# One-hot page rows of the slot map: made on GpSimd beside VectorE's cell rows, with TensorE waiting for both

## The chip, the cores and the metric

The kernel runs on one core of a Trainium2 chip. The metric is the device time of one execution in microseconds (us), as the median of several runs. The engines are TensorE (PE; its weight loads are listed apart as PEld), VectorE (DVE), ScalarE (ACT), GpSimd (POOL) and SyncE (SP), which issues most of the DMAs.

## What is computed

Four blocks in a row act on x, 2048 tokens (32 x 64) of 512 channels: a linear attention against a context, a mixing of four streams with 50 Sinkhorn steps, a second linear attention, and a mixture of experts. The change lies in the last one:

```python
scores = sigmoid(x @ gate_w.T) + bias              # 16 experts
topk_w, topk_idx = top_k(scores, 4)                # 4 of them for each token
cw = sum(one_hot(topk_idx, 16) * (topk_w / topk_w.sum())[..., None], axis=1)
z = silu(einsum('th,eih->eti', x, Wg)) * einsum('th,eih->eti', x, Wu)
out = einsum('eti,ehi->th', z * cw.T[:, :, None], Wd)
out = out + silu(x @ Sg.T) * (x @ Su.T) @ Sd.T     # a shared expert for all tokens
x = x + tanh(g_ffn[1]) * out
```

## The kernel before

The last block computes each expert for its own tokens only. It needs a table that says which token lies in which slot of the experts' regions, and it makes that table on the chip.

**Routing.** The 2048 tokens are 16 tiles (`T`) of 128 rows, one token to a partition. For each tile VectorE normalises the rows (`norm`, line 1854), TensorE turns them (`turn`, 1618), ScalarE copies the high parts (`high`, 1797), VectorE makes the low parts (`low`, 1860), and TensorE makes the 16 logits (`narrow_logits` 1629, `logits` 1638). Four tiles make a group (`GROUP`), so there are four groups (`GROUPS`). For a group, VectorE chooses the four experts of each token (`choose`, lines 1872 to 1891), TensorE ranks the tokens within their experts (`ranks`, 1648 and 1649), and VectorE works out the slot of each of the four choices (`place`, lines 1902 to 1922). A slot is a page and a cell: slot = 128 * page + cell, with 256 pages (`PAGES`) and 128 cells.

**Slot map.** A group has 16 pairs m of a tile and a choice, so there are 64 pairs in all. `mark` makes three rows for each pair on VectorE: one page row, a one-hot of 128x256 in bf16 (`page_hot`, line 1931), and two cell rows, one-hots of 128x128 in bf16 that hold the token's partition number plus one and its tile number (`cell_hot`, line 1934). `invert` on TensorE (line 1657) waits for the three rows of a pair and adds up two products of them into one bank. In the end that bank holds the token of every slot. The rows stand in rings of 8 (`HOT`): row m may be written when the product of pair m - 8 is done (`inverse_done`; it also counts one product of zeros ahead of the first pair).

**Order of the work.** Each engine's program is written out by hand. VectorE marks the pairs of group 0 behind tile 8, those of group 1 behind tile 12, those of group 2 behind the last tile. The pairs of group 3 come in two halves of 8, between the first two tiles of the expert stage (n = 0 and n = 1). TensorE has `invert` at the same places: behind `turn(8)`, behind `turn(12)`, behind the last logits, and in two halves behind tiles n = 1 and n = 2 of the expert stage. What stands behind `invert` on TensorE (turns, logits, `gate_up`, line 1709) waits until the group's last product is issued. The first six tiles of the expert stage (`FRONT`) use the shared expert, whose weights are there. Then come `order_experts`, `values`, `tables` and `name_tokens` on VectorE (n = 2 to 5), at whose end `tables_ready` lets GpSimd gather the tokens of the first routed tiles.

**GpSimd.** In this block it makes seven iotas at the start (lines 1575 to 1581), and then waits for `tables_ready`. From there on it issues one gather (line 1592) and one scatter (line 1599) for each routed tile. Its earlier instructions, in the other blocks, are copies, casts and elementwise products and differences (lines 579 to 603, 1169, 1308, 1313).

**Expert stage.** It has 95 tiles: 16 of the shared expert and 79 routed ones. Each has `gate_up` (1709), `silu` on ScalarE (1825), the product with it on VectorE (2033), `turn_hidden` (1721), `down` (1738), and an evacuation.

Of the kernel before, what the change touches and what calls it, by code (L numbers as in the profile page):

```python
# [16 lines left out]
class Count:  # L17
# [26 lines left out]
    def link(self, instruction):  # L44
        self.mark(instruction)
        self.wait()


def flamingo_program(nc, x, ctx_kv, wq, wk, wv, wo, bo, rms_gain, gates, w24, base24, sig_gate, w_branch,
                     gate_w, bias, wgu, wd, consts, out):  # L50
    f32, f32r, i32 = mybir.dt.float32, mybir.dt.float32r, mybir.dt.int32
    ALU, ACT, AX = mybir.AluOpType, mybir.ActivationFunctionType, mybir.AxisListType.X
# [3 lines left out]
    T = ROWS // P  # L56
# [19 lines left out]
    TOPK = 4  # L76

    ctx = ExitStack()
    with ctx:
        def sb(name, shape, dt=f32):  # L80
            return ctx.enter_context(nc.sbuf_tensor(name, shape, dt))

        def sem(name):
            return ctx.enter_context(nc.semaphore(name))
# [81 lines left out]
        e1t_done = sem("e1t_done")  # L166
        e1t_copied = sem("e1t_copied")
# [10 lines left out]
        def at_least(engine, semaphore, value):  # L178

            if not isinstance(value, int) or value > 0:  # L180
                engine.wait_ge(semaphore, value)

        def rsqrt(own, v, y, a, b):

# [588 lines left out]
        class RowStats:  # L773


            def __init__(self, name, updated):
                self.updated = updated
                self.summed, self.aggregated = sem(name + "_summed"), sem(name + "_aggregated")
# [587 lines left out]
        GROUP = 4  # L1366
        GROUPS = T // GROUP
        PAGES = E * ROWS // P
        HOT = 8
# [52 lines left out]
        page = sb("page", [P, T, TOPK])  # L1422
        cell = sb("cell", [P, T, TOPK])
        pages_i = comb[:, 3, E * E:E * E + PAGES].bitcast(i32)
        pages = sb("pages", [P, PAGES], mybir.dt.bfloat16)
# [5 lines left out]
        page_hot = sb("page_hot", [P, HOT, PAGES], mybir.dt.bfloat16)  # L1431
# [33 lines left out]
        ring_loaded = [sem(f"ring_loaded{i}") for i in range(RING)]  # L1465
        xg_loaded = [sem(f"xg_loaded{i}") for i in range(4)]
        scattered = [sem(f"scattered{i}") for i in range(2)]
        sum_loaded = [sem(f"sum_loaded{i}") for i in range(4)]

        turn_bank, gu_bank, zt_bank, down_bank = psum[0:2], psum[2:4], psum[4:6], psum[6:8]  # L1470
# [40 lines left out]
        with nc.Block() as block:  # L1511
# [60 lines left out]
            @block.gpsimd  # L1572
            def _(pool):
                G = nc.gpsimd
                G.iota(lane_i[:, :], pattern=[[0, 1]], base=0, channel_multiplier=1).then_inc(lanes_made, 1)
                G.iota(column_i[:, :], pattern=[[1, P]], base=0, channel_multiplier=0).then_inc(lanes_made, 1)
                G.iota(region_i[:, :], pattern=[[ROWS, E]], base=0, channel_multiplier=0).then_inc(lanes_made, 1)
                G.iota(shared_rows[:, :], pattern=[[P, T]], base=0, channel_multiplier=1).then_inc(lanes_made, 1)
                G.iota(pages_i[:, :], pattern=[[1, PAGES]], base=0, channel_multiplier=0).then_inc(lanes_made, 1)
                G.iota(numbers_i[:, :, 0], pattern=[[0, T]], base=1, channel_multiplier=1).then_inc(lanes_made, 1)  # L1580
                G.iota(numbers_i[:, :, 1], pattern=[[1, T]], base=0, channel_multiplier=0).then_inc(lanes_made, 1)

                def gather(j):

                    if j >= 4:
                        pool.wait_ge(x_turned, j - 3)
                        pool.wait_ge(weighed, min(j - 3, ROUTED))
                    if j < ROUTED:
                        index = token_of[:, j:j + 1]
                    else:  # L1590
                        index = shared_rows[:, j - ROUTED + FRONT:j - ROUTED + FRONT + 1]
                    G.indirect_dma_start(xg[:, j % 4, :], None, normed,  # L1592
                                         bass.IndirectOffsetOnAxis(index, 0)).then_inc(xg_loaded[j % 4], 16)

                def scatter(a):

                    pool.wait_ge(evacuated, a + 1)
                    at_least(pool, scattered[a % 2], 16 * (a // 2))
                    G.indirect_dma_start(routed[a % 2], bass.IndirectOffsetOnAxis(row_to[:, a:a + 1], 0), out_sb[:, a % 3, :], None,  # L1599
                                         compute_op=ALU.add).then_inc(scattered[a % 2], 16)  # L1600

                pool.wait_ge(tables_ready, 1)
                pool.wait_ge(weights_stored, 16 * GROUPS)
                for i in range(STAGED):
                    pool.wait_ge(normed_stored[i], 16 * ((T - 1 - i) // STAGED + 1))
                for j in range(GATHERS):
                    gather(j)
                    if 0 <= j - 8 < ROUTED:
                        scatter(j - 8)

            @block.tensor
            def _(pe):
# [39 lines left out]
                def invert(first, last):  # L1652

                    for m in range(first, last):
                        pe.wait_ge(cells_hot, 3 * (m + 1))
                        for half in range(2):
                            last = nc.tensor.matmul(inverse_bank[:, 2 * P * half:2 * P * (half + 1)],  # L1657
                                                    page_hot[:, m % HOT, P * half:P * (half + 1)],
                                                    cell_hot[:, m % HOT, :, :].rearrange("p a b -> p (a b)"),
                                                    start=False, stop=(m == T * TOPK - 1 and half == 1))  # L1660
                        last.then_inc(inverse_done, 1)
# [184 lines left out]
            def _(dve):  # L1846
                V = nc.vector
# [50 lines left out]
                def place(g):  # L1898

                    ts, bank = slice(GROUP * g, GROUP * (g + 1)), rank_bank[g % 2]  # L1900
                    chosen = mask[:, ts, :]
                    own.link(V.tensor_tensor_scan(out=order[:, :, :].rearrange("p t e -> p (t e)"),
                                                  data0=restart[:, :, :].rearrange("p t e -> p (t e)"),
                                                  data1=chosen.rearrange("p t e -> p (t e)"), initial=0.0,
                                                  op0=ALU.mult, op1=ALU.add))
                    own.link(V.tensor_tensor(picked[:, :, :, :], over_k(order[:, :, :]),
                                             kth[:, :].unsqueeze(1).unsqueeze(3).broadcast_to([P, GROUP, TOPK, E]),
                                             ALU.is_equal))
                    own.link(V.tensor_tensor(pick[:, ts, :, :], picked[:, :, :, :], over_k(chosen), ALU.mult))
                    dve.wait_ge(rank_done, g + 1)  # L1910
                    for t in range(GROUP * g, GROUP * (g + 1)):
                        cols = slice((GROUP + t % GROUP) * E, (GROUP + t % GROUP + 1) * E)
                        own.link(V.tensor_tensor(prior[:, t + 1, :], prior[:, t, :], bank[:, cols], ALU.add))
                    own.link(V.tensor_tensor(rank[:, :, :], prior[:, ts, :],
                                             bank[:, 0:GROUP * E].rearrange("p (t e) -> p t e", e=E), ALU.add))
                    V.sem_inc(rank_read)
                    own.link(V.tensor_tensor(picked[:, :, :, :], pick[:, ts, :, :], over_k(rank[:, :, :]), ALU.mult))
                    own.link(V.reduce_sum(row_f[:, ts, :], picked[:, :, :, :], axis=AX))
                    own.link(V.tensor_copy(page_i[:, :, :], row_f[:, ts, :]))
                    own.link(V.tensor_scalar(page_i[:, :, :], page_i[:, :, :], 7, None, ALU.logical_shift_right))  # L1920
                    own.link(V.tensor_copy(page[:, ts, :], page_i[:, :, :]))
                    own.link(V.scalar_tensor_tensor(out=cell[:, ts, :], in0=page[:, ts, :], scalar=-float(P),
                                                    in1=row_f[:, ts, :], op0=ALU.mult, op1=ALU.add))

                def mark(first, last):

                    own.wait()
                    for m in range(first, last):
                        t, k = m // TOPK, m % TOPK
                        dve.wait_ge(inverse_done, max(1, m - HOT + 2))  # L1930
                        V.tensor_scalar(page_hot[:, m % HOT, :], pages[:, :], page[:, t, k:k + 1], None,  # L1931
                                        ALU.is_equal).then_inc(cells_hot, 1)
                        for i in range(2):
                            V.tensor_scalar(cell_hot[:, m % HOT, i, :], cells[:, :], cell[:, t, k:k + 1],  # L1934
                                            numbers[:, t, i:i + 1], ALU.is_equal, ALU.mult).then_inc(cells_hot, 1)
# [266 lines left out]
```

## Time and profile before

| what | value |
|---|---|
| median of 3 runs (lowest to highest) | 1572.24 us (1568.49 to 1573.57) |
| the profiled execution's own time | 1577.95 us |
| its span, first to last instruction | 1576.1 us |
| busy in the span: PE, DVE, ACT, POOL | 1217.6, 1021.4, 758.5, 773.8 us |
| mean granted TensorE clock | 0.867 of full speed |

The span is what the trace covers, and the rest of the execution's time (1.85 us) lies around it. A busy engine is not always the one that sets the end. Which engine does so differs from stage to stage, so times of a stage are read from stretches of the trace.

### The profile page before, as it was taken

How to read it: one execution, taken by the hardware profiler on the slowest of the kernel's cores; microseconds unless marked ns; L12 is line 12 of the kernel's file. 1: busy time of each engine (PE TensorE's matmuls, PEld its weight loads, DVE VectorE, ACT ScalarE, POOL GpSimd, SP SyncE). 2: the span in 40 equal slices, each digit the busy share in tenths (PEclk: the TensorE clock that was granted, in tenths of full speed). 3: DMA queues.
4: the chain of work that ended last, by engine and by line, in shares of the span. 5: the costliest groups of instructions: out<-in, count | busy, mean ns of one | idle time of the engine just before them, and what ended most of it. 6: DMA issues, size and time to landing. Idle time of an engine off the chain costs nothing. (4 is left out here: it accounts for less than half of the span.)

```text
span 1576.1 us, 30487 instructions
## 1 busy us (share of the span) xinstructions
PE 1217.6 (77%) x8230; PEld 940.0 (60%) x8231; DVE 1021.4 (65%) x2694; ACT 758.5 (48%) x1817; POOL 773.8 (49%) x832
## 2 busy tenths in 40 slices
PE   4789888899888855800059666687999999998997
PEld 3566666666666645800059533345787888776885
DVE  7877777777777638398977797887333333332338
ACT  4677777777777722377745222110233333333331
POOL 4798999998999940000046231001354554554440
PEclk9899999999999977555579776558899999999998
DMA  7344454554445430050000003104568698999977
GB/s 247 122 154 148 133 158 148 160 157 129 146 154 159 154 115 1 34 193 0 0 1 0 0 0 121 68 1 167 171 109 256 123 264 244 264 263 275 258 166 268
DMA packets 92026, 218.06 MB, mean 138 GB/s; under 512 B 15200, under 2 KB 15456, under 8 KB 87328
## 3 DMA queue, kind: packets, MB, share of 16 engines
q1 hardware_dynamic: 73440, 172.17, 31.9%
q0 software_dynamic: 18496, 44.78, 14.3%
q8 instruction: 45, 0.74, 0.2%
q14 instruction: 45, 0.37, 0.1%
HBM read 125.29 MB, written 91.62 MB: 138 GB/s over the span
## 5 line engine op out<-in xcount | busy, mean ns | idle before, releaser
L1592 POOL DMA_INDIRECT xg<-normed,token_of x79 | 77.6, 982 | 257.0 <-DVEq L2027 126.1
L2045 DVE TENSOR_TENSOR xt_lo<-bank,xt_hi 128x512 fp32r<-128x512 f32 x89 | 61.5, 691 | 174.7 <-ACT xt_hi L1843 174.7
L1599 POOL DMA_INDIRECT routed<-out_sb,comb x79 | 125.5, 1588 | 75.7 <-DMA routed<-out_sb,comb 54.6
L1709 PE MATMUL bank<-ring_hi,xt_hi 128*128 (+1 forms) x356 | 150.5, 423 | 15.3 <-SPq L1528 14.0
L662 DVE TENSOR_REDUCE nmax<-bank 128x1 f32<-128x512 f32 x128 | 88.2, 689 | 94.3 <-PE bank L416 94.1
L1709 PE MATMUL bank<-ring_hi,xt_lo 128*128 (+1 forms) x356 | 143.2, 402 | 0.0
L1709 PE MATMUL bank<-ring_lo,xt_hi 128*128 (+1 forms) x356 | 142.4, 400 | 0.0
L1825 ACT ACTIVATE silu<-bank 128x256 f32<-128x256 f32 x95 | 36.6, 385 | 210.7 <-PE bank L1709 210.6
L603 POOL TENSOR_TENSOR piece_lo<-piece,piece_hi 128x512 fp32r<-128x512 f32 x102 | 131.1, 1285 | 8.2
L589 POOL TENSOR_TENSOR pq_sb<-eq,rq 128x512 f32<-128x512 f32 x128 | 133.6, 1044 | 0.0
L1149 PE MATMUL bank<-pre,y 128*128 128x128 f32 x128 | 17.9, 285 | 142.0 <-DVE y L1208 142.0
L527 ACT ACTIVATE ek<-bank,nmax 128x512 f32<-128x512 f32 x128 | 88.0, 688 | 69.9 <-DVE nmax L662 68.4
L579 POOL TENSOR_TENSOR halves<-eq 128x256 f32<-128x256 f32 x128 | 99.7, 779 | 40.2 <-ACT eq L538 40.2
L2033 DVE TENSOR_TENSOR zs<-silu,bank 128x256 f32<-128x256 f32 x95 | 39.9, 420 | 114.5 <-ACT silu L1825 108.9
L1838 ACT ACTIVATE out_sb<-bank,slot_weight 128x512 f32<-128x512 f32 x79 | 54.4, 688 | 114.8 <-PE bank L1738 59.7
L408 PE MATMUL bank<-cst,ek 128*128 128x128 f32 x512 | 79.5, 279 | 29.6 <-ACT pT L533 23.2
L1149 PEld LDWEIGHTS bank<-pre,y 128*128 128x128 f32 x128 | 16.4, 200 | 142.1 <-DVE y L1208 142.1
L1169 POOL TENSOR_TENSOR pre<-cst,pp 128x512 f32<-128x512 f32 x16 | 16.8, 1051 | 164.1 <-SPq L1139 138.1
L408 PEld LDWEIGHTS bank<-cst,ek 128*128 128x128 f32 x512 | 61.8, 142 | 57.8 <-ACT ek L527 33.0
L516 ACT ACTIVATE ekT<-bank 128x512 f32<-128x512 f32 x128 | 76.0, 594 | 41.8 <-PE bank L408 39.8
L376 PE MATMUL bank<-ekT,ctxT 128*64 128x128 f32 x1024 | 85.5, 288 | 12.3 <-ACT g_sb L521 12.3
L601 POOL CAST piece_hi<-piece 128x512 fp32r<-128x512 f32 x102 | 81.5, 799 | 26.8 <-DMA piece<-in_wgu 24.8
(341 smaller groups left out, 3610.1 us busy)
## 6 DMA issues: line engine op xcount, KB each, us to landing
ring_hi<-w_hi SPq DMA_DIRECT2D x18, 1536.0 KB, 8.4
ring_lo<-w_lo SPq DMA_DIRECT2D x18, 1536.0 KB, 13.2
w_hi<-piece_hi SPq DMA_DIRECT2D x102, 256.0 KB, 2.1
w_lo<-piece_lo SPq DMA_DIRECT2D x102, 256.0 KB, 2.4
piece<-in_wgu SPq DMA_DIRECT2D x68, 256.0 KB, 3.6
piece<-in_wd SPq DMA_DIRECT2D x34, 256.0 KB, 3.0
routed<-zeros SPq DMA_DIRECT2D x34, 256.0 KB, 3.0
comb<-routed SPq DMA_DIRECT2D x32, 256.0 KB, 4.8
```

Of the source, the lines that this page charges most:

```text
L376: last = nc.tensor.matmul(pg[C * b:C * b + C, c * P:(c + 1) * P], ctxT[:, place, i, C * b:C * b + C], ekT[:, (2 * c + b) % 4, i, :], start ...
L408: last = nc.tensor.transpose(tr[:, i * P:(i + 1) * P], ek[:, (s - 1) % 2, i * P:(i + 1) * P], ident)
L516: nc.scalar.activation(ekT[:, (s - 1) % 4, :, :], tr[:, :].rearrange("p (i c) -> p i c", c=P), ACT.Copy).then_inc(ekT_ready, 1)
L527: nc.scalar.activation(ek[:, s % 2, :], pk[:, :], ACT.Exp, bias=nmax[:, s:s + 1], accum_out=sk[:, parity, s:s + 1]).then_inc(ek_ready, 1)
L579: nc.gpsimd.tensor_tensor(halves[:, :, :], e[:, :, 0:D // 2], e[:, :, D // 2:D], ALU.add).then_inc(half_summed, 1)
L589: nc.gpsimd.tensor_tensor(pq_sb[:, k, :].rearrange("p (h d) -> p h d", d=D), eq[:, k, :].rearrange("p (h d) -> p h d", d=D), rq[:, k, :].u ...
L601: nc.gpsimd.tensor_copy(piece_hi[:, c % 2, :], piece[:, c % 2, :]).then_inc(piece_high, 1)
L603: nc.gpsimd.tensor_tensor(piece_lo[:, c % 2, :], piece[:, c % 2, :], piece_hi[:, c % 2, :].bitcast(f32), ALU.subtract).then_inc(piece_spli ...
L662: nc.vector.tensor_reduce(nmax[:, s:s + 1], pk[:, :], AX, ALU.max, negate=True).then_inc(kmax_ready, 1)
L1592: G.indirect_dma_start(xg[:, j % 4, :], None, normed, bass.IndirectOffsetOnAxis(index, 0)).then_inc(xg_loaded[j % 4], 16)
L1599: G.indirect_dma_start(routed[a % 2], bass.IndirectOffsetOnAxis(row_to[:, a:a + 1], 0), out_sb[:, a % 3, :], None, compute_op=ALU.add).the ...
L1709: last = nc.tensor.matmul(gu_bank[n % 2][:, :].rearrange("p (r m i) -> p r m i", r=1, m=2), v[:, c, :], w[:, :, :, c, :], start=(c == 0 an ...
```

## The change

GpSimd gets a loop ahead of its wait for `tables_ready`. It makes all 64 page rows, group by group, when VectorE has announced the group's pages. VectorE keeps the two cell rows of each pair. TensorE waits, for each pair, for the count of page rows and for the count of cell rows. No semaphore is added: two that the first block has counted to 16 (`e1t_done`, `e1t_copied`) are used again, with 16 added to each value that is waited for (`Again`).

```diff
+class Again:
+    def __init__(self, semaphore, counted):
+        self.semaphore, self.counted = semaphore, counted
...
         def at_least(engine, semaphore, value):
             if not isinstance(value, int) or value > 0:
-                engine.wait_ge(semaphore, value)
+                if isinstance(semaphore, Again):
+                    engine.wait_ge(semaphore.semaphore, semaphore.counted + value)
+                else:
+                    engine.wait_ge(semaphore, value)
...
+        pages_found, pages_hot = Again(e1t_done, T), Again(e1t_copied, T)
...
@@ GpSimd, ahead of pool.wait_ge(tables_ready, 1) @@
+                for g in range(GROUPS):
+                    at_least(pool, pages_found, g + 1)
+                    for m in range(GROUP * TOPK * g, GROUP * TOPK * (g + 1)):
+                        t, k = m // TOPK, m % TOPK
+                        pool.wait_ge(inverse_done, max(1, m - HOT + 2))
+                        G.tensor_scalar(page_hot[:, m % HOT, :], pages[:, :], page[:, t, k:k + 1], None,
+                                        ALU.is_equal).then_inc(pages_hot.semaphore, 1)
...
@@ TensorE, invert @@
                     for m in range(first, last):
-                        pe.wait_ge(cells_hot, 3 * (m + 1))
+                        at_least(pe, pages_hot, m + 1)
+                        pe.wait_ge(cells_hot, 2 * (m + 1))
...
@@ VectorE, the end of place, then mark @@
                                                     in1=row_f[:, ts, :], op0=ALU.mult, op1=ALU.add))
+                    V.sem_inc(pages_found.semaphore)
...
                         dve.wait_ge(inverse_done, max(1, m - HOT + 2))
-                        V.tensor_scalar(page_hot[:, m % HOT, :], pages[:, :], page[:, t, k:k + 1], None,
-                                        ALU.is_equal).then_inc(cells_hot, 1)
                         for i in range(2):
                             V.tensor_scalar(cell_hot[:, m % HOT, i, :], cells[:, :], cell[:, t, k:k + 1],
                                             numbers[:, t, i:i + 1], ALU.is_equal, ALU.mult).then_inc(cells_hot, 1)
```

## Rows read from the trace of the kernel before

**Rows 1.** The page: busy line of the engines; granted clock by slices

```profile
PE 1217.6 (77%) x8230; PEld 940.0 (60%) x8231; DVE 1021.4 (65%) x2694; ACT 758.5 (48%) x1817; POOL 773.8 (49%) x832
...
PEclk9899999999999977555579776558899999999998
```

**Rows 2.** Busy time in three of the five marking stretches, all engines

```profile
core 0: us, PE busy (x) PEld busy (x) DVE busy (x) ACT busy (x) POOL busy (x), PEclk, DMA share, GB/s
998.65:1008.93 10.28, 9.02 (x30) 1.96 (x30) 10.28 (x48) 0.00 (x0) 0.00 (x0) 0.50 0.00 1
...
1068.90:1074.04 5.14, 4.15 (x14) 0.91 (x14) 5.14 (x24) 0.00 (x0) 0.00 (x0) 0.54 0.00 0
1074.71:1079.85 5.14, 5.14 (x23) 4.00 (x22) 5.14 (x25) 0.66 (x2) 0.00 (x0) 0.86 0.00 0
```

**Rows 3.** Who waited for whom from 996 to 1085 us

```profile
PEld bank L1657 <- DVE cell_hot L1934: 39.7, 56, 4.5
ACT ring_hi L1797 <- PE bank L1618: 34.2, 7, 14.7
```

**Rows 4.** VectorE in order of time, around the first marking stretch

```profile
996.48 0.22 DVE L1914 TENSOR_TENSOR rank<-prior,bank 128x64 f32<-128x64 f32 x1
996.84 0.42 DVE L1917 TENSOR_TENSOR comb<-kv_all,rank 128x256 f32<-128x256 f32 x1
...
998.65 0.28 DVE L1931 TENSOR_SCALAR page_hot<-pages,page 128x256 bf16<-128x256 bf16 x1
998.86 0.53 DVE L1934 TENSOR_SCALAR cell_hot<-cells,cell,numbers 128x128 bf16<-128x128 bf16 x2
999.30 0.28 DVE L1931 TENSOR_SCALAR page_hot<-pages,page 128x256 bf16<-128x256 bf16 x1
...
1008.49 0.52 DVE L1934 TENSOR_SCALAR cell_hot<-cells,cell,numbers 128x128 bf16<-128x128 bf16 x2
```

**Rows 5.** ScalarE and VectorE behind the first marking stretch

```profile
1010.57 0.60 ACT L1797 ACTIVATE ring_hi<-bank 128x512 fp32r<-128x512 f32 x1 [14.73 <-PE bank L1618]
1011.20 0.69 DVE L1860 TENSOR_TENSOR ring_lo<-bank,ring_hi 128x512 fp32r<-128x512 f32 x1 [1.73 <-ACT ring_hi L1797]
```

**Rows 6.** The cell rows by their tile: durations in ns, smallest, median, largest

```profile
L1934 DVE TENSOR_SCALAR cell_hot<-cells,cell,numbers x128: 296/303/314, 998.9 to 1079.6; 128x128 bf16<-128x128 bf16 x128
```

**Rows 7.** VectorE and TensorE at the end of the last stretch

```profile
1079.65 1.92 PE L1657 MATMUL bank<-cell_hot,page_hot 128*128 128x256 bf16 x16
...
1080.52 0.73 DVE L2054 SCALAR_TENSOR_TENSOR x_all<-bank,tanh_g,x_all 128x512 f32<-128x512 f32 x1
1081.17 0.15 DVE L1950 TENSOR_TENSOR counts<-prior 128x16 f32<-128x16 f32 x1
```

**Rows 8.** GpSimd's nearest instructions by their lines: ns, smallest, median, largest

```profile
L1308 POOL COPY kvf<-kv_all x16: 282/288/487, 896.1 to 962.3; 128x128 f32 x10, 128x128 f32<-128x128 f32 x6
L601 POOL CAST piece_hi<-piece x102: 602/612/1149, 21.3 to 574.6; 128x512 fp32r<-128x512 f32 x102
L579 POOL TENSOR_TENSOR halves<-eq x128: 712/734/1191, 23.3 to 555.8; 128x256 f32<-128x256 f32 x128
```

**Rows 9.** GpSimd, then VectorE, in order of time from 915 to 923 us

```profile
917.08 1.07 POOL L1313 TENSOR_TENSOR p<-e,rc 128x512 f32<-128x512 f32 x1 [2.61 <-DVE rc L1352]
918.09 0.49 POOL L1308 COPY kvf<-kv_all 128x128 f32 x1
922.29 1.13 POOL L1313 TENSOR_TENSOR p<-e,rc 128x512 f32<-128x512 f32 x1 [3.71 <-PE bank L1284]
...
917.10 1.33 DVE L1326 TENSOR_SCALAR y2c<-x_all,mv,rstd 128x512 f32 x1
...
922.04 0.45 DVE L1326 TENSOR_SCALAR y2c<-x_all,mv,rstd 128x512 f32 x1
```

**Rows 10.** GpSimd's first gather, in order of time

```profile
1097.55 1.17 POOL L1592 DMA_INDIRECT xg<-normed,token_of  x1 [126.08 <-DVEq L2027]
```

**Rows 11.** Busy time of the routed stage, columns as in rows 2

```profile
1107.00:1576.10 469.10, 443.29 (x2142) 359.64 (x2142) 181.41 (x470) 156.65 (x346) 208.89 (x164) 0.97 0.82 222
```

## The prediction

> **What bounds the kernel now.** I read the page first. Over the whole span no engine is busy for more than 77%, and the granted clock falls to about half in the middle slices [rows 1]. So the stage decides, not the span. The block's marking lies between 996 and 1085 us. There five stretches hold all 64 pairs. In three of them (10.28 us each; the first one stands for them) and in two half as long (5.14 us each) VectorE is busy from end to end, the granted clock is 0.50 to 0.54 in all but the last, which is TensorE's lower level of 1.2 GHz to within the edges, and GpSimd does nothing [rows 2]. They add up to 41.1 us. The list of waits for this part is headed by TensorE's waits for a cell row: 39.7 us in 56 waits. ScalarE's waits for the turn that stands behind the products come next, one of them 14.7 us long [rows 3].
>
> Who is last in a pair? A page row and its two cell rows repeat every 0.64 us (10.28 us / 16). Of that the page row takes 0.21 us (998.65 to 998.86) and the two cell rows 0.44 us (998.86 to 999.30) [rows 2, 4]. TensorE waits in nearly every pair (56 of 64). At the end, on the upper clock, it makes eight pairs' products in 1.92 us [rows 7], 0.24 us a pair, so at most 0.48 us on the lower clock. So VectorE sets the pace, and TensorE is next. What follows a stretch is a chain without slack: the last products, then turn, ScalarE's copy at 1010.57, VectorE's low part at 1011.20, 2.3 us after its last mark ended [rows 4, 5]. A microsecond in one of the first three stretches is a microsecond at the end.
>
> **The change, part by part.**
>
> *VectorE loses the page rows.* Alone, it would then need 0.44 us for a pair: 16 x 0.20 = 3.2 us less in each long stretch, 1.6 us less in the first short one. The second short one is covered on its other side: TensorE reaches that half's products only at 1079.65, when it has issued the down product whose bank VectorE adds at 1080.52, right behind its marks [rows 7]. So VectorE could be there only a little sooner. I count 0.5 us there, with bounds of 0 and 1.6. The most that the change can give is 3 x 3.2 + 1.6 + 0.5 = 11.7 us, less its own costs; with TensorE at 0.48 us it is 3 x 2.6 + 1.3 + 0.5 = 9.6 us.
>
> *GpSimd gets 64 page rows of 128x256.* The trace has no comparison on GpSimd. Its copy of 128x128 takes 0.288 us and its cast of 128x512 takes 0.612 us; the straight line between them gives 0.40 us for 256 columns. Its two-input sum of 128x256 takes 0.734 us [rows 8]. A comparison with a number for each partition has one stream, but more work in each element than a copy. It lies between, and I take 0.55 us, near the middle, with 0.40 and 0.73 as bounds. That alone is above VectorE's 0.44 us, so GpSimd would be the one to wait for.
> The Trainium skill (GPSIMD Engine Reference, Engine selection) holds that GpSimd's one-input operations run roughly at line rate; the copy and the cast of rows 8 agree with it. By that the row would be 0.40 us, which is priced as a rival below.
>
> *The two engines get in each other's way.* A one-input VectorE instruction of 128x512 takes 0.45 us alone (922.04). The same one, issued 0.02 us after a GpSimd instruction at 917.08, took 1.33 us and ended 0.28 us after that one. Then GpSimd's copy at 918.09 took 0.49 us in place of 0.29 and ended 0.15 us after VectorE's [rows 8, 9]. Each stood until the other was through. The copy could run its first 0.14 us (0.29 - 0.15) under VectorE's work; the rest could not. These are f32 instructions of 512 columns. The cell rows are bf16, 128 columns and 0.303 us [rows 6], and no GpSimd work overlaps them now, so blocking of those is an inference from the nearest rows. If it holds, GpSimd's page rows, one behind the other, leave about 0.14 us open between two of them. VectorE's cell rows follow each other at 0.22 us, so one of them gets through for each page row, and the second waits for the next opening. While GpSimd makes 16 page rows, VectorE makes 8 of its 16 pairs. The ring of 8 doesn't stop this for long: page row m needs the product of pair m - 8. VectorE does the other 8 pairs undisturbed. A long stretch lasts 16 x 0.55 + 8 x 0.44 = 12.3 us, where it was 10.3: 2.0 us more, 6.1 us for three. The first short one lasts 8 x 0.55 + 4 x 0.44 = 6.2 us: 1.0 more. In the second short one GpSimd is ahead, since TensorE's tile lies between: I keep the gain of 0.5 us.
> The Trainium skill (SBUF — State Buffer, Who interferes with whom) calls this an exclusive lock on a pair of ports, held for a whole instruction and only by some of VectorE's forms; rows 9 agree. By VectorE: DVE Perf Modes (What auto-detection actually checks) a bf16 row from and to SBUF is such a form. By both the sum is mine; without them it is the first rival's.
>
> *Small parts.* VectorE announces each group's pages once. The announcement that it already makes ahead of 996.84 leaves 0.36 us from start to start behind an instruction of 0.22 us [rows 4], so about 0.1 us each, 0.4 us in all (bounds 0 and 0.6). TensorE's second wait in each pair is hidden by the first, where it stands anyway; without that cover, with TensorE as the bound, it would be some 0.08 us x 64 = 5 us, an estimate from what TensorE idles for each pair now ((10.28 - 9.02) / 16) [rows 2], since no row shows such a wait by itself. On GpSimd's queue the new loop stands ahead of the gathers. It ends near 1080 us, and the first gather starts at 1097.55 after 126.08 us of idling for VectorE's tables [rows 10]. Nothing is late there, nor on SP's queue, where the loads of routed weights start behind VectorE's order of the experts and move with it. The routed stage (TensorE busy 443 of 469 us) has the same work, and only begins earlier or later [rows 11].
>
> Sum: 6.1 + 1.0 - 0.5 + 0.4 = **7.0 us more**. The profiled execution took 1577.95 us (span 1576.1), so it would take about 1585. The median of the runs is 5.7 us lower, 1572.24, and I forecast against that: **1579.2 us**. A measurement of this kernel tells about 0.3% (4.7 us) from no change.
>
> **The rivals.**
>
> *First, faster: the short bf16 rows don't block, and a page row takes 0.5 us or less.* For it: their work on data is much shorter than that of rows 9. Then a pair takes the longer of the two rows. At 0.45 us: 3 x (7.2 - 10.3) - 1.5 - 0.5 + 0.4 = -10.9 us; at 0.50 us it is 3 x (8.0 - 10.3) - 1.1 - 0.5 + 0.4 = -8.1 us. So some 1562 to 1564 us. It turns at 0.64 us for a page row, where GpSimd would be as slow as VectorE was with all three. Chance 0.28.
>
> *Second, nearly even.* Either they block and a page row takes only 0.40 us: 16 x 0.40 + 8 x 0.44 = 9.9 us, 3 x -0.4 - 0.2 - 0.1 = -1.5 us, or they don't block and it takes 0.60 us: 3 x -0.7 - 0.3 - 0.1 = -2.5 us. 1570 to 1571 us. Chance 0.18.
>
> *Third, GpSimd's comparison is slower than its two-input sum.* At 0.73 us with blocking it is 3 x 4.9 + 2.4 - 0.1 = 17 us more; at 0.80 us some 21, near 1593 us. Against it: no GpSimd elementwise instruction of this kernel costs more for each column than the sum does. Chance 0.15.
>
> *Fourth, no effect*, because the stretches are covered by something else. Rows 3 and 5 speak against it. 1572 us, chance 0.05.
>
> **How the numbers follow.** The forecast's own case (blocking, 0.45 to 0.73 us for a page row) has 0.34 and gives +1.6 to +17 us, of which 0.04 lies within 0.3%. Faster by over 0.3% is the first rival: 0.28. Within 0.3%: 0.04 + 0.18 + 0.05 = 0.27. Slower: 0.30 + 0.15 = 0.45. Both signs are well possible, so the case's own range is 1574 to 1589 us, and the whole range takes in most of the first rival and of the third: 1562 to 1592 us. About 0.08 is left out at each end.
>
> **What would show it.** The median of GpSimd's new row is the first number to read: 0.55 us, with single ones longer where VectorE holds them up. Cell rows that last 0.5 us or more in place of 0.303 show the blocking; if they stay at 0.30 to 0.31 us while GpSimd works, the step on blocking is wrong. The stretches from a group's first mark to its last product should be 12.3 us in place of 10.3, with GpSimd done about 3.5 us before VectorE. In the list of waits TensorE should wait for both rows. The first gather should start about 7 us later than 1097.55, and the rest should have its length. A routed stage that is longer or shorter by more than 2 us would be a cause that isn't in this sum.

## The result, and the profile after

The changed kernel takes 1590.02 us in the median of 4 runs (1587.07 to 1595.1), beside 1572.9 us for the kernel before (4 runs). The ratio is 1.0108, with a 95% interval of 1.0083 to 1.0133: 17 us slower. The profiled execution took 1589.6 us, with a span of 1587.7 us.

The page after has these lines in the place of [rows 1]:

```profile
PE 1214.9 (77%) x8231; PEld 936.2 (59%) x8231; DVE 1019.8 (64%) x2630; ACT 758.6 (48%) x1817; POOL 832.1 (52%) x896
...
PEclk9999999999999977555589776558899999998998
```

GpSimd is busy for 58 us more (832.1, where it was 773.8). TensorE and VectorE have hardly changed. The profile's own span grew by 11.6 us only, so where did the 17 us arise? Next come windows of the changed kernel. They are cut at the first instruction of `place` in each group and at the first gather; the columns are those of [rows 2]:

```profile
995.11:1026.12 31.01, 18.83 (x78) 9.54 (x77) 20.09 (x78) 3.36 (x7) 15.43 (x16) 0.56 0.11 36
1026.12:1054.51 28.39, 18.20 (x69) 9.14 (x67) 18.96 (x73) 2.76 (x6) 14.39 (x16) 0.50 0.04 11
1054.51:1078.36 23.85, 17.16 (x63) 8.28 (x64) 18.01 (x71) 2.27 (x4) 14.39 (x16) 0.55 0.03 3
1078.36:1113.78 35.42, 28.29 (x131) 20.36 (x129) 29.18 (x111) 3.30 (x10) 14.40 (x16) 0.90 0.32 125
1113.78:1587.70 473.92, 442.53 (x2150) 359.30 (x2150) 181.73 (x470) 157.54 (x347) 213.29 (x168) 0.96 0.83 226
```

The same cuts in the traces of all kernels of this study give the length of each part (us):

| kernel | group 0 | group 1 | group 2 | group 3 to first gather | the four | routed stage |
|---|---|---|---|---|---|---|
| before | 25.87 | 24.28 | 20.08 | 32.89 | 103.12 | 478.55 |
| changed | 31.01 | 28.39 | 23.85 | 35.42 | 118.67 | 473.92 |
| e2, GpSimd beside | 27.43 | 26.00 | 21.41 | 35.65 | 110.49 | 474.72 |
| e3, half on GpSimd | 24.73 | 23.49 | 19.53 | 34.45 | 102.20 | 473.47 |
| e4, a third on GpSimd | 25.88 | 24.64 | 19.94 | 34.38 | 104.84 | 473.27 |
| e7, 128 columns | 25.44 | 23.35 | 19.12 | 32.66 | 100.57 | 474.15 |
| e6, half on ScalarE | 23.02 | 21.43 | 17.72 | 31.50 | 93.67 | 477.11 |
| e9, a quarter on ScalarE | 25.23 | 23.65 | 19.27 | 32.61 | 100.76 | 475.47 |
| e8, one more product | 24.43 | 22.85 | 19.16 | 33.86 | 100.30 | 469.60 |
| e1, probe, else as before | 25.89 | 24.30 | 20.86 | 33.21 | 104.26 | 472.31 |

The marking stage is 15.6 us longer, and each of its four parts is longer. The routed stage is the same work in all of these kernels but e7, which finds no token in the upper pages. Its length varies by up to 9 us from trace to trace, also between before and e1, whose code is the same there. The trace of before had a long one, so the spans alone show too small a difference. Times of whole kernels are compared by their runs below, and parts by this table. Its own scatter is about 1 us for the four parts together, judged by one pair: before and e1 have 103.1 and 104.3.

Next, the tiles of the two kinds of rows in the changed kernel. The durations are in ns: smallest, median, largest. The first line is GpSimd's new page row, the second VectorE's cell row, which was 296/303/314 in [rows 6]:

```profile
L1618 POOL TENSOR_SCALAR page_hot<-pages,page x64: 914/920/1230, 999.4 to 1096.1; 128x256 bf16<-128x256 bf16 x64
...
L1952 DVE TENSOR_SCALAR cell_hot<-cells,cell,numbers x128: 301/462/545, 999.5 to 1092.5; 128x128 bf16<-128x128 bf16 x128
```

Who waited for whom from 996 to 1100 us (us in total, times, longest), which answers to [rows 3]:

```profile
PEld bank L1676 <- POOL page_hot L1618: 55.1, 56, 4.8
ACT ring_hi L1816 <- PE bank L1636: 43.4, 7, 19.9
...
PE bank L1676 <- DVE cell_hot L1952: 22.2, 32, 4.4
```

TensorE now waits for GpSimd in 56 pairs, 55.1 us, where it waited 39.7 us for VectorE. The last line names cell rows, but 13.4 of its 22.2 us are the four waits ahead of a group's first pair. Within the stretches VectorE is far ahead: in the first its 28 first cell rows, 14 pairs, are done at 1006.62, when TensorE has made 7 pairs. There the waits are for page rows. The turn behind the products comes up to 19.9 us late for ScalarE, where it was 14.7. The stretch of the first group in order of time, which answers to [rows 4, 5]:

```profile
999.06 0.18 DVE L1941 SCALAR_TENSOR_TENSOR cell<-page,row_f 128x16 f32<-128x16 f32 x1
999.39 15.43 POOL L1618 TENSOR_SCALAR page_hot<-pages,page 128x256 bf16<-128x256 bf16 x16 [27.20 <-DVEq L1943]
999.46 7.16 DVE L1952 TENSOR_SCALAR cell_hot<-cells,cell,numbers 128x128 bf16<-128x128 bf16 x28 [0.23 <-DVE cell L1941]
...
1001.44 0.61 PE L1676 MATMUL bank<-cell_hot,page_hot 128*128 128x256 bf16 x2 [0.39 <-DVE cell_hot L1952]
...
1002.44 0.61 PE L1676 MATMUL bank<-cell_hot,page_hot 128*128 128x256 bf16 x2 [0.39 <-DVE cell_hot L1952]
...
1007.09 0.74 DVE L1952 TENSOR_SCALAR cell_hot<-cells,cell,numbers 128x128 bf16<-128x128 bf16 x2 [0.46 <-PE bank L1676]
...
1008.65 0.53 DVE L1873 TENSOR_SCALAR out_sb<-x_all,mv,rstd 128x512 f32<-128x512 f32 x1
...
1012.18 0.13 PEld L1676 LDWEIGHTS bank<-cell_hot,page_hot 128*128 128x128 bf16 x2 [0.76 <-POOL page_hot L1618]
...
1013.08 0.13 PEld L1676 LDWEIGHTS bank<-cell_hot,page_hot 128*128 128x128 bf16 x2 [0.77 <-POOL page_hot L1618]
```

VectorE's 28 first cell rows are through after 7.2 us, and it leaves the stretch at 1008.65, 9.2 us after it began. GpSimd takes 15.43 us for its 16 rows. In this stretch the products come at GpSimd's pace of 1.00 us while VectorE works beside it (1001.44, 1002.44), and of 0.90 us when VectorE is idle (1012.18 to 1013.08). So GpSimd ends the stretch, 6 us after VectorE, and TensorE holds the next turn back until then. The stretch of the second group looks a little different:

```profile
1030.40 14.39 POOL L1618 TENSOR_SCALAR page_hot<-pages,page 128x256 bf16<-128x256 bf16 x16 [15.59 <-DVEq L1943]
1030.48 9.88 DVE L1952 TENSOR_SCALAR cell_hot<-cells,cell,numbers 128x128 bf16<-128x128 bf16 x32 [0.23 <-DVE cell L1941]
```

Here GpSimd keeps 0.90 us a row (14.39 / 16) from the first to the last, beside VectorE's marks and behind them. Only VectorE is held up: 0.31 us for each cell row (9.88 / 32), where it was 0.22. So 0.90 us is the row's own length. Why GpSimd lost another 0.1 us a row in the first group stays open.

### The profile page after: what moved, and what is told of

Read it like the earlier page. It is cut to its first block and busy times, and to the rows that moved or that the text cites. A ratio compares the mean times of both kernels' runs of the same rounds, so it can differ in the third digit from the quotient of the medians.

```text
span 1587.7 us, 30562 instructions
## 1 busy us (share of the span) xinstructions
PE 1214.9 (77%) x8231; PEld 936.2 (59%) x8231; DVE 1019.8 (64%) x2630; ACT 758.6 (48%) x1817; POOL 832.1 (52%) x896
```

## The experiments

**e1: what does a page row cost on GpSimd without the marking beside it?** The kernel before, with 18 rows on GpSimd in its idle time ahead of the marks, three of each form. The outputs are unused.

```diff
+                forms = (
+                    lambda i: G.tensor_scalar(probe_ob[i], probe_b[:, :], probe_s[:, 0:1], None, ALU.is_equal),
+                    lambda i: G.tensor_scalar(probe_ob[i], probe_b[:, :], 3.0, None, ALU.is_equal),
+                    lambda i: G.tensor_scalar(probe_ob[i][:, 0:128], probe_b[:, 0:128], probe_s[:, 0:1], None, ALU.is_equal),
+                    lambda i: G.tensor_scalar(probe_of[i % 3], probe_f[:, :], probe_s[:, 0:1], None, ALU.is_equal),
+                    lambda i: G.tensor_scalar(probe_ob[i], probe_b[:, :], probe_s[:, 0:1], None, ALU.mult),
+                    lambda i: G.tensor_copy(probe_ob[i], probe_b[:, :]),
+                )
...
```

> The kernel before, with 18 rows on GpSimd put into its idle time ahead of the first marks, three of each of six forms, with all outputs unused. Theory A (the page row is long by itself): the first form, the changed kernel's own page row (128x256 bf16, is_equal with a number for each partition), takes 0.90 to 0.93 us alone, as in the changed kernel (median 0.920). Rival B (VectorE's cell rows stretch it): alone it takes 0.75 us or less. If the comparison is what costs, the product of the same shape is shorter by 0.1 us or more; if the dtype does, the f32 form differs; if the columns do, the 128-column form takes about half (0.5 us); if the number for each partition does, the form with a constant is shorter by about 0.1 us. The copy of 256 columns should take 0.40 us, the value on the line between the shown copy and cast.

Each line is one form, in the order of the edit (the fourth, from `probe_f`, is the one in f32), with the smallest, median and largest duration in ns:

```profile
L1598 POOL TENSOR_SCALAR comb<-zs,probe_s x3: 957/990/995, 974.4 to 976.3; 128x256 bf16<-128x256 bf16 x3
...
L1599 POOL TENSOR_SCALAR comb<-zs x3: 842/966/1082, 977.4 to 979.4; 128x256 bf16<-128x256 bf16 x3
...
L1600 POOL TENSOR_SCALAR comb<-zs,probe_s x3: 595/595/844, 980.3 to 981.7; 128x128 bf16<-128x128 bf16 x3
...
L1601 POOL TENSOR_SCALAR comb<-zs,probe_s x3: 921/922/1047, 982.4 to 984.2; 128x256 f32<-128x256 f32 x3
...
L1602 POOL TENSOR_SCALAR comb<-zs,probe_s x3: 917/995/1000, 985.3 to 987.2; 128x256 bf16<-128x256 bf16 x3
...
L1603 POOL COPY comb<-zs x3: 396/399/400, 988.3 to 988.9; 128x256 bf16<-128x256 bf16 x3
```

The page row takes 0.96 to 1.00 us with nothing of the marking beside it, a little more than the 0.90 to 0.93 expected. These rows aren't alone, though. The windows of the first and the fourth form, with the columns of [rows 2], show what else ran:

```profile
974.40:977.30 2.90, 0.79 (x4) 0.39 (x2) 2.83 (x12) 1.17 (x2) 2.88 (x3) 0.50 0.96 398
982.40:985.30 2.90, 2.90 (x15) 2.55 (x15) 1.33 (x3) 0.64 (x2) 2.83 (x3) 0.50 1.05 406
```

VectorE is busy with other rows for 2.83 of 2.90 us beside the first form, and for 1.33 beside the fourth, whose median is 0.92 us. So e1 by itself doesn't separate theory A from rival B. The changed kernel does: there a row takes 0.90 us also while VectorE is idle (1012.18 to 1013.08), so rival B falls and theory A holds. What e1 adds is the comparison of forms. A constant, f32, or a product in place of the comparison gives the same to within what three samples and this company tell. Of what was varied only the number of columns matters (0.595 us for 128), and the copy takes 0.399 us as expected. What costs is the form, an operation with a scalar: 2.3 to 2.5 times the copy of the same size, and more than the two-input sum (0.734 us, [rows 8]).

**e2: what do the two engines cost each other?** VectorE makes all three rows as before. GpSimd makes the 64 page rows as well, into unused memory.

```diff
+                        at_least(pool, pages_hot, m - 5)
+                        G.tensor_scalar(spare_hot[m % 6], pages[:, :], page[:, t, k:k + 1], None,
                                         ALU.is_equal).then_inc(pages_hot.semaphore, 1)
...
```

> The kernel before (VectorE makes all three rows), and GpSimd makes the 64 page rows as well, into unused memory that nobody waits for. Theory A with little blocking: the cell rows grow from 0.303 to about 0.46 us as in the changed kernel, a pair from 0.64 to 0.75 to 0.90 us, and the time grows by 6 to 14 us. Rival B (one VectorE row for each GpSimd row): three rows a pair, so 2.7 us a pair while GpSimd works, GpSimd's 16 rows cover 5 pairs, and a long stretch lasts 14.4 + 11 x 0.64 = 21 us, 35 us more in all. Rival C (short bf16 rows don't block at all): pairs stay at 0.64 us and the time stays within 1 us of before.

1581.99 us (5 runs), ratio 1.0071 (1.0046 to 1.0096): 9 us slower by the medians and 11 by the ratio, with no more work on the path. VectorE, and GpSimd's line, in order of time within the second stretch:

```profile
1030.82 4.35 POOL L1619 TENSOR_SCALAR comb<-pages,page 128x256 bf16<-128x256 bf16 x4
1031.31 0.27 DVE L1952 TENSOR_SCALAR page_hot<-pages,page 128x256 bf16<-128x256 bf16 x1
...
1031.51 0.53 DVE L1955 TENSOR_SCALAR cell_hot<-cells,cell,numbers 128x128 bf16<-128x128 bf16 x2
1031.95 0.28 DVE L1952 TENSOR_SCALAR page_hot<-pages,page 128x256 bf16<-128x256 bf16 x1
...
1032.15 0.60 DVE L1955 TENSOR_SCALAR cell_hot<-cells,cell,numbers 128x128 bf16<-128x128 bf16 x2
1032.67 0.41 DVE L1952 TENSOR_SCALAR page_hot<-pages,page 128x256 bf16<-128x256 bf16 x1
...
1032.87 0.69 DVE L1955 TENSOR_SCALAR cell_hot<-cells,cell,numbers 128x128 bf16<-128x128 bf16 x2
1033.48 0.27 DVE L1952 TENSOR_SCALAR page_hot<-pages,page 128x256 bf16<-128x256 bf16 x1
```

A pair starts at 1031.31, the next at 1031.95, then 1032.67 and 1033.48: 0.64, 0.72 and 0.81 us, and 0.72 us over three pairs. Some rows are held for 0.1 to 0.2 us, others not at all. The cell rows have a median of 360 ns. Both are below what theory A expected (0.75 to 0.90 us and 0.46 us), though the time is within its 6 to 14 us. In return GpSimd's rows have a median of 1018 ns, where 920 is their length in the changed kernel. So blocking of the short bf16 rows exists (rival C falls), but VectorE gets more than four rows through for each of GpSimd's (three for each 0.72 us, against one in 1.02 us), not one (rival B falls). In the stretches of the three long groups that is 0.08 us x 16 = 1.3 us each, and the parts grew by 1.3 to 1.7 us. The last part grew by 2.8 us, which this count doesn't explain.

**e3 and e4: part of the page rows back on VectorE**, every second one, or two of three. In e4 the condition is `m % 3 == 2`.

```diff
+        def on_pool(m):
+
+            return m % 2 == 1
...
```

> The changed kernel with every second page row given back to VectorE. Theory A: GpSimd's 8 rows of a group take 7.2 to 8 us and no longer end last; VectorE takes 8 x 0.64 + 8 x 0.44 = 8.6 us without blocking and about 10 us with cell rows at 0.3 us each; so 0 to 1.6 us less than before in a long stretch, 0 to 5 us less in all, 1568 to 1573 us. Rival B (GpSimd's rows are long only where VectorE blocks them): GpSimd's rows shorten to 0.7 us or less, since VectorE blocks less.

> The changed kernel with two of three page rows given back to VectorE. Theory A: GpSimd's 5 or 6 rows of a group take about 5 us; VectorE takes 16 x 0.64 - 5.3 x 0.20 = 9.2 us without blocking and about 10 us with it: 0 to 1 us less than before in a long stretch, 0 to 4 us less in all. If e3 is slower than this one, blocking costs more than the saved rows.

e3: 1572.23 us (12 runs), ratio 0.9994 (0.998 to 1.0009). e4: 1573.06 us (12 runs), ratio 1.0001 (0.9986 to 1.0015). Both are back at the kernel before, and neither is faster. GpSimd's rows don't get shorter when there are fewer (median 948 ns in both), which again speaks against rival B. With its 8 rows in 7.6 to 7.9 us GpSimd isn't last any more. Where did VectorE's saved 1.6 us go? From its first mark's start to its last one's end VectorE takes 10.49, 10.34 and 10.54 us in e3's three long groups. It took 10.36, 10.36 and 10.35 before, and takes 8.8 in each in e6 below, where the same rows have left it and GpSimd does nothing. So in e3 blocking costs as much as the moved rows saved. That e3's parts are still 1.1, 0.8 and 0.6 us shorter isn't due to VectorE's stretch, but to what lies outside it; the granted clock is 0.71, 0.65 and 0.58 in these parts, and e8 shows what it is worth. The last part is 1.6 us longer: of that 0.7 us lies in TensorE's tile between the two halves (5.5 us at a clock of 0.75, where it was 4.9 us at 0.86), the rest in the first half.

**e7: the page rows of 128 columns in place of 256.** The upper half of each page row stays zero, so this kernel leaves out the tokens in pages from 128 on.

```diff
-                        G.tensor_scalar(page_hot[:, m % HOT, :], pages[:, :], page[:, t, k:k + 1], None,
+                        G.tensor_scalar(page_hot[:, m % HOT, 0:P], pages[:, 0:P], page[:, t, k:k + 1], None,
                                         ALU.is_equal).then_inc(pages_hot.semaphore, 1)
...
```

> The changed kernel with GpSimd's page rows of 128 columns in place of 256; the upper half of the page rows stays zero, so tokens in pages from 128 on aren't found. Theory A (GpSimd's own duration sets the pace): the row falls from 0.92 to about 0.60 us (0.595 alone), a pair to 0.60 to 0.68 us, a long stretch to about 10 to 10.5 us as before the change, and the time to within 3 us of before (14 to 19 us less than the changed kernel). Rival B (the cost lies in the handing over between the three engines, the waits and counts, not in the row's length): pairs stay above 0.8 us and at most half of the 17 us comes back.

1570.36 us (10 runs), ratio 0.9983 (0.9967 to 0.9998). The row takes 600 ns, 16 of them 9.35 to 9.77 us, and the whole 17 us come back, with 3 us on top. They come back where they were lost: the four parts are 18.1 us shorter than those of the changed kernel, and the routed stage, which has fewer tokens to find, stays in the range of the others. The waits, counts and announcements are the same as in the changed kernel, so they aren't what costs; rival B falls.

**e6: every second page row on ScalarE**, none on GpSimd. It takes two activations for each row: the distance of each column from the page, then one minus that, not below zero (`kth[:, 0:1]` holds 1).

```diff
+                        nc.scalar.activation(slot, pages[:, :], ACT.Abs, bias=page[:, m // TOPK, m % TOPK:m % TOPK + 1],
+                                             scale=-1.0).then_inc(lanes_made, 1)
...
+                        nc.scalar.activation(page_hot[:, m % HOT, :], slot, ACT.Relu, bias=kth[:, 0:1],
+                                             scale=-1.0).then_inc(pages_hot.semaphore, 1)
...
```

> Every second page row goes from VectorE to ScalarE, as two activations (the distance of each column from the page, then one minus that, not below zero), none to GpSimd; TensorE waits for both counts as in the change. ScalarE has no work in the stretches and no share in what GpSimd and VectorE contend for. If what took the gain of the half-and-half version on GpSimd was blocking, cell rows stay at 0.303 us here, a long stretch takes 8 x 0.64 + 8 x 0.44 = 8.6 us in place of 10.3, and the time is 3 to 6 us below before (1567 to 1570 us). If another engine is next (TensorE at 0.43 to 0.48 us a pair on the lower clock, or ScalarE, whose two activations of 256 columns should take 0.35 to 0.45 us each), the gain is under 2 us.

1563.1 us (5 runs), ratio 0.9926 (0.9911 to 0.9941): 11 us faster than the kernel before, twice what was expected. The tiles first: the second activation, then VectorE's cell rows.

```profile
L1855 ACT ACTIVATE page_hot<-comb,kth x32: 491/493/494, 999.4 to 1067.6; 128x256 bf16<-128x256 bf16 x32
...
L1993 DVE TENSOR_SCALAR cell_hot<-cells,cell,numbers x128: 304/307/313, 998.9 to 1070.0; 128x128 bf16<-128x128 bf16 x128
```

Cell rows stay at 307 ns. With the same rows taken from VectorE as in e3 the time is 9 us lower. The windows of e6, cut like those above (the granted clock is the number ahead of the last two):

```profile
994.32:1017.34 23.02, 15.00 (x78) 8.00 (x77) 20.28 (x86) 10.45 (x23) 0.00 (x0) 0.72 0.14 48
1017.34:1038.77 21.43, 12.97 (x69) 6.21 (x67) 17.87 (x82) 9.86 (x22) 0.00 (x0) 0.74 0.05 15
1038.77:1056.49 17.72, 14.30 (x65) 7.80 (x66) 16.23 (x79) 9.41 (x20) 0.00 (x0) 0.74 0.02 3
1056.49:1087.99 31.50, 26.52 (x129) 19.06 (x127) 28.05 (x119) 10.45 (x26) 0.00 (x1) 0.95 0.35 134
```

The four parts are 9.4 us shorter. VectorE's saved rows are 8 x 0.20 = 1.6 us in each long stretch and 0.8 to 1.6 us in the two halves together, so 5.6 to 6.4 us. The other 3 to 4 us lie outside VectorE's stretches and go with the clock: 0.72 to 0.74 here, where those parts of before have 0.57, 0.50 and 0.55.

**e8: the clock by itself.** The kernel before, with one product more for each pair of the first three groups, of constants, into an unused part of a bank.

```diff
+                        if m < (GROUPS - 1) * GROUP * TOPK:
+                            pe.wait_ge(narrow_copied, 4 + 2 * (m // (GROUP * TOPK)))
+                            nc.tensor.matmul(narrow_bank[:, 3 * P:4 * P], cells[:, :], cells[:, :], start=True, stop=True)
```

> The kernel before, with one more product of 128 columns behind the two of each pair in the first three stretches, of constants into an unused part of a bank that nobody reads. It asks what the granted clock was worth in the version with ScalarE, where the four parts of the marking stage were 9.4 us shorter while VectorE's saved rows account for 5.6. Theory D (a TensorE that is occupied more densely is granted the upper clock, and the turns and tiles behind a stretch run faster): the granted clock of the first three parts rises from 0.50 to 0.57 to about 0.7, and they get 0.5 to 1.3 us shorter each, 2 to 4 us in all, though the kernel does more work. Rival E (the clock stays at 0.50 to 0.57, and the 3.9 us have another cause): the time is that of before or up to 1 us above it.

1567.43 us (12 runs), ratio 0.9965 (0.9951 to 0.9978). A kernel that only does more work is 5 to 6 us faster. The windows:

```profile
992.70:1017.13 24.43, 14.98 (x94) 8.96 (x93) 21.84 (x94) 3.31 (x7) 0.00 (x0) 0.78 0.13 45
1017.13:1039.98 22.85, 14.51 (x85) 8.19 (x83) 19.44 (x90) 2.71 (x6) 0.00 (x0) 0.72 0.05 14
1039.98:1059.14 19.16, 15.34 (x81) 9.57 (x82) 17.79 (x88) 2.27 (x4) 0.00 (x0) 0.77 0.02 2
```

TensorE in order of time, at the start of the first stretch and behind it:

```profile
1000.29 0.61 PE L1657 MATMUL bank<-cell_hot,page_hot 128*128 128x256 bf16 x2
1000.69 0.31 PE L1664 MATMUL bank<-cells 128*128 128x128 bf16 x1
...
1001.57 0.39 PE L1657 MATMUL bank<-cell_hot,page_hot 128*128 128x256 bf16 x2
1001.80 0.22 PE L1664 MATMUL bank<-cells 128*128 128x128 bf16 x1
...
1007.63 0.61 PE L1618 MATMUL bank<-cst,xg 128*128 128x128 f32 x4
```

The same turn in the kernel before:

```profile
1009.47 1.06 PE L1618 MATMUL bank<-cst,xg 128*128 128x128 f32 x4
```

The two products of a pair take 0.61 us from the first start to the last end at 1000.29 and 0.39 us from 1001.57 on: within the stretch TensorE goes from the lower level of its clock (1.2 GHz) to the upper one (2.4 GHz), and the turn behind it takes 0.61 us (1007.63), where it was 1.06 us before. VectorE's pace of 0.64 us stays. The three parts are 3.8 us shorter than those of before, within theory D's 2 to 4 us. The last part, to which nothing was added, is 1.0 us longer than before's. That microsecond lies in TensorE's tile between the two halves, 5.9 us at a clock of 0.70, where it was 4.9 us at 0.86; why the clock is lower just there wasn't found. So the four parts together are 2.8 us shorter, while the runs say 5 to 6 (3.5 to 7.7 by the interval); where the rest lies can't be read beside the routed stage's scatter.

**e9: every fourth page row on ScalarE** (`m % 4 == 1`).

> As the version with ScalarE, but only every fourth page row goes there. VectorE saves 4 x 0.20 = 0.8 us in a long stretch, 2.8 us over the stage. If what counts is VectorE's saved time, the time is 2 to 4 us below before; if the larger part of the gain hangs on the clock and the clock needs the denser products, the clock stays at 0.57 or below and the gain is 3 us at most; if it comes as readily as with half the rows (0.72), 5 to 7 us.

1570.29 us (12 runs), ratio 0.9976 (0.9963 to 0.9989): 3 to 4 us faster. The clock of its first three parts is 0.50, 0.57 and 0.56. The four parts are 2.4 us shorter: VectorE's 2.8 us come out and little else. So the clock's part of the gain came with half of the rows moved, and not with a quarter.

## Why the prediction was right, and where its steps were not

The forecast was slower, 1579.2 us against a median of 1572.24, with a range up to 1592. Measured were 1590.02: 17 us more in place of 7. The side is right and the range holds it, but only just: the case that the forecast stood on had 1574 to 1589 us. The sum has a term that was too small and one of the wrong form, and the two errors partly cancel (step 4).

1. *VectorE sets the pace before, and the stretches lie on the path.* Right. All of the marking stage's 15.6 us reached the first gather, which moved from 1097.55 to 1113.78, and the runs' 17 us leave nothing that the routed stage absorbed. In the traces that stage is 4.6 us shorter, more than the 2 us that the forecast took for a sign of another cause; but before's trace has the longest of all, and e1, with the same code there, has 472.3 us.
2. *The page row's cost on GpSimd, 0.55 us with 0.40 and 0.73 as bounds.* This is the term that was mis-sized: 0.92 us in the kernel, and 0.96 to 1.00 in e1, outside both bounds. The step took the line between copy and cast as a floor and the two-input sum as a ceiling, because a row with one stream should not cost more than one with two. In e1 it does. The form with a scalar costs 2.5 ns for each column ((0.92 - 0.595) us / 128), and what makes it slow isn't the comparison. The third rival had this row, with a chance of 0.15 and 17 to 21 us. The time that came out is the one of 0.73 us with the forecast's overlap, so the rival's number fits by the same cancelling. By the rule of the Trainium skill (GPSIMD Engine Reference, Engine selection), roughly line rate for one input, the row would be 0.40 us; that holds for the copy and fails for this form.
3. *Blocking.* That VectorE's cell rows and GpSimd's page rows hold each other up was inferred from instructions of 512 columns in f32, and it is so: 303 to 462 ns in the median. But the form of the step was wrong. It let one VectorE row through for each GpSimd row, and had VectorE end the stretch. In fact 28 cell rows went through in 7.2 us beside some 7 page rows, and GpSimd came last. GpSimd's row doesn't hold up VectorE for all of its length but 0.14 us. Which part of it does wasn't measured. Nor was blocking small for that: e3 shows that it takes back all that half of the page rows saved VectorE. The Trainium skill's rule (SBUF — State Buffer, Who interferes with whom) has an exclusive lock for a whole instruction. The blocking agrees with it; the whole instruction doesn't, for this pair of forms, since in e2 more than four VectorE rows pass in one GpSimd row.
4. *The sum closes with the right size and the right overlap, not with the size alone.* By the forecast's own form a row of 0.92 us gives 16 x 0.92 + 8 x 0.44 = 18.2 us for a long stretch and 28 us in all, near 1600 us and outside the range. A row too short and an overlap too costly pulled the forecast opposite ways, and that the range holds the time is partly luck. As the trace has it, GpSimd's rows alone count. A long stretch of 16 rows lasts 15.4 us in group 0 and 14.4 in groups 1 and 2 against 10.3: 5.1 + 4.1 + 4.1 = 13.3 us, and the three parts grew by 5.1, 4.1 and 3.8 us. In the fourth group 8 rows of 0.90 us make 7.2 against 5.1, so 2.1 us, and the part grew by 2.5 us, with the announcement and TensorE's slower tile in it.
5. *Small parts.* The announcement costs 0.13 us (cell rows start 0.40 us after the last instruction of `place`, where it was 0.27), as counted. TensorE's second wait shows nowhere (e7).
6. *The first rival* (faster, 1562 to 1564 us) had its turning point at 0.64 us for a page row. e7, with 0.60 us, came out 0.17% under the kernel before, which fits; nothing between 0.60 and 0.92 us was run to place the point more closely.
7. What no step had: the granted clock as a term of the sum. In the changed kernel it makes no difference: it is 0.56, 0.50 and 0.55 in the first three parts, as before. It is what separates e6 and e8 from the count of saved rows.

## What to carry to other kernels

Before work is moved to GpSimd, price the very form there: a tensor with a scalar cost 2.3 to 2.5 times a copy of the same size here, and more than two tensors. A bound from another form of the same engine is no bound. The idle engine that was worth using was the one beside which the busy one kept its pace (cell rows of 307 ns): ScalarE's two activations for a row beat GpSimd's one instruction, by 9 us with the same number of rows moved. Beside GpSimd VectorE's long stretch didn't get shorter at all (10.3 to 10.5 us, against 8.8 beside ScalarE). And where TensorE trickles behind another engine on its lower clock, look at what runs right behind it: there a denser TensorE, even with unused products, gave back 0.35%.

## What the runs showed of the hardware that was not expected

- GpSimd's operation with a scalar, 128x256: 0.92 to 1.00 us in the median, for a comparison or a product, bf16 or f32, with a constant or a number for each partition. 128x128: 0.595 us. The copy of 128x256: 0.399 us.
- TensorE at the lower clock in a stretch where it made two products of 256 columns each 0.64 us. With one more of 128 columns in each pair it was granted the upper clock in the stretch (0.61 us for a pair's products at 1000.29, 0.39 us from 1001.57 on), and the kernel got faster by 0.35% (0.22 to 0.49%).
- ScalarE's activations of 128x256 in bf16, from and to SBUF, take 493 and 508 ns, where the estimate was 0.35 to 0.45 us.
